# Attention sums through TensorE, expert outputs produced turned, and GpSimd in the expert loop and the norms

**Profiler page.** One profiled execution on the slowest core, in us unless ns is written; L12 is line 12 of the kernel. 1 busy time (PEld: TensorE's weight loads), 2 busy tenths in 40 slices (PEclk: granted clock), 3 DMA queues, 4 the chain that ended last, 5 costly groups with the idle time before them and its releaser, 6 DMA issues. The chain is left out here.

```text
span 621.3 us, 8870 instructions
## 1 busy us (share of the span) xinstructions
PE 482.0 (78%) x3148; PEld 326.0 (52%) x3150; DVE 422.4 (68%) x1240; ACT 278.1 (45%) x627; POOL 114.6 (18%) x65
## 2 busy tenths in 40 slices
PE   5555858899718978998998987767848899785866
PEld 3334644344405557687786786424435347564635
DVE  4658951999682368869779786549964576569553
ACT  2347624465313745483673542247732332254331
POOL 1005523555280000000000000168600000101000
PEclk9767985999856789999999998879975899976769
DMA  8500000000000000000000000000010000000001
GB/s 333 225 0 2 1 1 0 1 2 1 2 1 1 1 1 0 1 2 1 1 2 1 1 1 2 0 1 2 1 36 1 0 1 1 1 1 1 1 1 34
DMA packets 5055, 10.27 MB, mean 17 GB/s; under 512 B 530, under 2 KB 3730, under 8 KB 4628
## 3 DMA queue, kind: packets, MB, share of 16 engines
q1 hardware_dynamic: 5012, 9.71, 4.2%
HBM read 9.19 MB, written 0.52 MB: 16 GB/s over the span
## 5 line engine op out<-in xcount | busy, mean ns | idle before, releaser
L938 PE MATMUL bank<-HT,pack 128*128 128x256 f32 x128 | 41.1, 417 | 9.4 <-DVE scratch L972 4.9
L215 PE MATMUL bank<-pack,H 128*128 128x128 f32 x56 | 16.7, 436 | 36.7 <-DVE H L202 36.5
L1299 POOL TENSOR_TENSOR KT<-scratch 128x512 f32<-128x512 f32 x2 | 2.5, 1265 | 216.7 <-DVE scratch L1290 216.7
L1030 DVE TENSOR_REDUCE rowmax<-bank 128x8 f32<-128x512 f32 x32 | 22.0, 686 | 26.6 <-PE bank L1151 26.4
L1177 PE MATMUL bank<-scratch,probsT 128*128 128x128 f32 x256 | 35.2, 282 | 1.8 <-ACT probsT L1227 1.1
L1177 PEld LDWEIGHTS bank<-scratch,probsT 128*128 128x128 f32 x256 | 32.7, 194 | 6.9 <-issue 3.7
L753 ACT ACTIVATE probs<-probs 128x512 f32<-128x512 f32 x32 | 19.6, 630 | 35.1 <-DVE probs L802 35.1
L797 DVE TENSOR_REDUCE rowmax<-bank 128x8 f32<-128x512 f32 x32 | 20.8, 683 | 20.7 <-PE bank L649 20.7
L1151 PE MATMUL bank<-KBD,scratch 128*128 128x128 f32 x256 | 33.8, 275 | 0.0
L215 PEld LDWEIGHTS bank<-pack,H 128*128 128x128 f32 x56 | 9.6, 178 | 45.1 <-issue 31.0
L1233 ACT COPY QT<-bank 128x256 f32<-128x256 f32 x32 | 11.9, 373 | 46.0 <-PE bank L1159 46.0
(11 more groups left out here) (322 smaller groups left out, 1232.4 us busy)
## 6 DMA issues: line engine op xcount, KB each, us to landing
pack<-in_pack SPq DMA_DIRECT2D x1, 2048.0 KB, 10.8
pack<-in_pack SPq DMA_DIRECT2D x1, 1736.0 KB, 15.3
pack<-in_pack SPq DMA_DIRECT2D x1, 1163.5 KB, 18.2
pack<-in_pack SPq DMA_DIRECT2D x1, 576.5 KB, 5.3
X<-in_x SPq DMA_DIRECT2D x1, 512.0 KB, 4.4
ctxT<-in_ctxt SPq DMA_DIRECT2D x1, 512.0 KB
pack<-in_pack SPq DMA_DIRECT2D x1, 512.0 KB, 11.6
QT<-in_ctx SPq DMA_DIRECT2D x1, 512.0 KB
```

Of the source, the lines that this page charges most:

```text
L215: ins = pe.transpose(bank[banks[t // 4]][:, P * (t % 4):P * (t % 4) + P], src(t), ident)
L938: ins = pe.matmul(out[:, 0:2 * P], W("e_k" if kind == "K" else "e_q", P * i, P), HT[:, 2 * P * q:2 * P * q + 2 * P], start=True, stop=True)
L1030: o.link(v.tensor_reduce(m, scores, AX.X, ALU.max))
```

**Old kernel.**

- Median of 3 runs: 621.99 us (621.5 to 623.11)
- Profiled execution: 623.08 us, span 621.3 us, mean granted clock 0.879
- Busy: PE 482.0 us, DVE 422.4, ACT 278.1, POOL 114.6

**Reference program.**

```python
x = x + tanh(g_xattn[0]) * L0_xattn(layernorm(x), ctx)
x = x + tanh(g_ffn[0])   * L0_ffn(layernorm(x))      # product keys
x = x + tanh(g_xattn[1]) * L1_xattn(layernorm(x), ctx, ctx, positions, mask)
x = x + tanh(g_ffn[1])   * L1_ffn(layernorm(x))      # experts that are attentions
x = x + tanh(g_xattn[2]) * L2_xattn(layernorm(x), ctx)
x = x + tanh(g_ffn[2])   * L2_ffn(layernorm(x))
x = x + tanh(g_xattn[3]) * L3_xattn(ctx, layernorm(x))
x = x + tanh(g_ffn[3])   * L3_ffn(layernorm(x))

# L1_xattn, 16 heads of 8
scores = Q @ K.T * 8**-0.5 - slope[h] * (query_pos - key_pos)   # then the mask
e = exp(scores - max(scores)); attn = e / (1 + sum(e)); out = (attn @ V) @ W_o.T
# L2_xattn, 16 heads of 8: rotary positions, plain softmax
attn = softmax(Q @ K.T * 8**-0.5); out = (attn @ V) @ Wo.T
# L1_ffn: a router picks 2 of 8 experts for a token; expert e is self-attention, 16 heads of 8
p = softmax((x @ qw[e].T + qb[e]) @ (x @ kw[e].T + kb[e]).T * 8**-0.5)
out += gate[e] * ((p @ (x @ vw[e].T + vb[e])) @ ow[e].T + ob[e])
```

**Modification.**

- Norms: GpSimd adds epsilon and raises to the power -0.5, in place of ScalarE's root and VectorE's reciprocal.
- Attentions: the keys are spread over 8 columns of heads instead of 16, by GpSimd alone and for all 8 tiles ahead, and a score product contracts 64 rows instead of 128. The probabilities are not scaled; TensorE sums the turned ones with a matrix of ones, in 16 further instructions a tile, and VectorE multiplies the outputs (128x128) by the reciprocal of those sums. One step of the pipeline goes. In L1 the position bias of the second half of the heads is added by VectorE instead of by a product with the identity.
- Expert units: GpSimd scales the probabilities by reciprocal sum times gate before they are turned. The value product has its operands swapped, so that its output is turned already; VectorE multiplies it by the mask of chosen experts (`pick_t`), GpSimd adds the two slots. The four turns of the output and ScalarE's copy of them go.

```diff
+        def norm_pool(g, n):
             for j in range(2):
-                a.wait_ge(var_ready, 2 * n + j + 1)
-                a.activation(rstd[:, 4 * j:4 * j + 4], MV[:, 4 * j:4 * j + 4, 1], ACT.Sqrt, bias=W("eps"))\
-                    .then_inc(std_ready, 1)
+                half = slice(4 * j, 4 * j + 4)
+                g.wait_ge(var_ready, 2 * n + j + 1)
+                g.tensor_scalar(shifted[:, half], MV[:, half, 1], EPS, None, ALU.add).then_inc(own_pool, 1)
+                g.wait_ge(own_pool, 2 * n + j + 2)
+                g.tensor_tensor(rstd[:, half], shifted[:, half], minus_half[:, 0:4], ALU.pow).then_inc(std_ready, 1)
+            g.wait_ge(std_ready, 2 * n + 2)
...
-                    pe.wait_ge(a_kbd[0], g + 1)
-                    pe.wait_ge(a_kbd[1], g + 1)
+                    pe.wait_ge(a_kbd, g + 1)
                     q0 = P * (g % RING_Q)
+                    if g > 0:
+                        pe.wait_ge(a_sub, 2 * g - 1)
+                    if A.biased:
+
+                        pe.matmul(bank[S_BANK[0]][:, :], ident,
+                                  bias1[:, i, 0:8, :].rearrange("p h k -> p (h k)"), start=True, stop=False)
+                    if g > 0:
+                        pe.wait_ge(a_sub, 2 * g)
+                    for b in range(2):
+                        for half in range(2):
+
+                            rows = slice(SEQ * half, SEQ * half + SEQ)
+                            ins = pe.matmul(bank[S_BANK[half]][SEQ * b:SEQ * b + SEQ, :],
+                                            QT[rows, q0 + SEQ * b:q0 + SEQ * b + SEQ],
+                                            A.keys[rows, i, b].rearrange("p h k -> p (h k)"),
+                                            start=not A.biased or half == 1, stop=True)
+                            if b == 1:
+                                ins.then_inc(a_s, 1)
...
-                            ins = pe.matmul(bank[O_BANK][V_COLS * (j // 2):V_COLS * (j // 2 + 1), SEQ * b:SEQ * b + SEQ],
-                                            VMu[:, g % RING_V, b, j, :], PTB[:, at:at + SEQ],
-                                            start=(j % 2 == 0), stop=(j % 2 == 1))
+                            pe.matmul(bank[O_BANK][V_COLS * (j // 2):V_COLS * (j // 2 + 1), SEQ * b:SEQ * b + SEQ],
+                                      VMu[:, g % RING_V, b, j, :], PTB[:, at:at + SEQ],
+                                      start=(j % 2 == 0), stop=(j % 2 == 1))
+
+                    if A.biased:
+                        pe.matmul(bank[O_BANK][:, P:2 * P], W("ones", rows=1), W("ones", rows=1),
+                                  start=True, stop=False)
+                    for j in (0, 2, 4, 6, 1, 3, 5, 7):
+                        at = 1024 * (g % 2) + P * j
+                        ins = pe.matmul(bank[O_BANK][V_COLS * (j // 2):V_COLS * (j // 2 + 1), P:2 * P],
+                                        W("sum_cols", V_COLS * (j % 2), V_COLS), PTB[:, at:at + P],
+                                        start=(j % 2 == 0 and not A.biased), stop=(j % 2 == 1))
...
-                    for half in range(2):
-                        v.wait_ge(a_exp, 2 * g + half + 1)
-                        v.tensor_reduce(sums[half], probs[:, 8 * half:8 * half + 8], AX.X, ALU.add)\
-                            .then_inc(a_sum, 1)
-                    for half in range(2):
-                        v.wait_ge(a_sum, 2 * g + half + 1)
-                        if A.biased:
-                            o.link(v.tensor_scalar(sums[half], sums[half], 1.0, None, ALU.add))
-                        v.reciprocal(sums[half], sums[half]).then_inc(a_inv, 1)
-                    v.wait_ge(a_inv, 2 * g + 1)
-                    v.tensor_scalar(r, sums[0], gated, None, ALU.mult).then_inc(a_r, 1)
-                    v.wait_ge(a_inv, 2 * g + 2)
-                    v.scalar_tensor_tensor(probs[:, 8:16], probs[:, 8:16], gated,
-                                           sums[1][:, :, None].to_broadcast([P, 8, SEQ]), ALU.mult, ALU.mult)\
-                        .then_inc(a_norm[1], 1)
...
+                        if A.biased and half == 1:
+                            o.link(v.tensor_tensor(scores, scores, bias1[:, i, 8:16, :], ALU.add))
                         v.tensor_reduce(m, scores, AX.X, ALU.max).then_inc(a_max, 1)
-                    if g >= 2:
-                        v.wait_ge(a_t, 2 * (g - 1))
-                    for half, (probs, scores, m) in enumerate(parts):
+                        if g >= 2 and half == 0:
+                            v.wait_ge(a_t, 2 * (g - 1))
                         v.wait_ge(a_max, 2 * g + half + 1)
                         v.tensor_tensor(probs, scores, m[:, :, None].to_broadcast([P, 8, SEQ]),
                                         ALU.subtract).then_inc(a_sub, 1)
+                i = s - lead_pv
+                if 0 <= i < A.n:
+
+                    g = A.first + i
+                    v.wait_ge(a_pv, g + 1)
+                    v.reciprocal(inverse, bank[O_BANK][:, P:2 * P]).then_inc(a_inv, 1)
+                    v.wait_ge(a_inv, g + 1)
+                    if g >= 2:
+                        v.wait_ge(a_out, g - 1)
+                    v.tensor_tensor(OTB[:, P * (g % 2):P * (g % 2) + P], bank[O_BANK][:, 0:P], inverse, ALU.mult)\
+                        .then_inc(a_ots, 1)
 
         def attend_pool(gp, A):
-            for s in range(A.n + lead_n):
-                i = s - 1
-                if 0 <= i < A.n:
-
-                    g = A.first + i
-                    if A.rope:
-                        gp.wait_ge(rope_k, 2)
-                    else:
-                        gp.wait_ge(a_k, g + 1)
-                    if g >= RING_K:
-                        gp.wait_ge(a_s, 2 * (g - RING_K + 1))
-                    keys = KT[:, P * (g % RING_Q):P * (g % RING_Q) + P].rearrange("p (b k) -> p b k", b=2)
-                    shape = [P, 2, POOL_HEADS, SEQ]
-                    gp.tensor_tensor(A.keys[:, g % RING_K, :, 0:POOL_HEADS, :], keys[:, :, None, :].to_broadcast(shape),
-                                     W("head_rows", 0, POOL_HEADS)[:, None, :, None].to_broadcast(shape), ALU.mult)\
-                        .then_inc(a_kbd[0], 1)
-                i = s - lead_n
-                if 0 <= i < A.n:
-
-                    g = A.first + i
-                    gp.wait_ge(a_r, g + 1)
-                    at = 1024 * (g % 2)
-                    probs = PB[:, at:at + HALF].rearrange("p (h k) -> p h k", h=8)
-                    r = rsum[:, 8 * (g % 2):8 * (g % 2) + 8]
-                    gp.tensor_tensor(probs, probs, r[:, :, None].to_broadcast([P, 8, SEQ]), ALU.mult)\
-                        .then_inc(a_norm[0], 1)
+            for i in range(A.n):
+
+                g = A.first + i
+                if A.rope:
+                    gp.wait_ge(rope_k, 2)
+                else:
+                    gp.wait_ge(a_k, g + 1)
+                keys = KT[:, P * (g % RING_Q):P * (g % RING_Q) + P].rearrange("p (b k) -> p b k", b=2)
+                shape = [P, 2, PAIRS_H, SEQ]
+                gp.tensor_tensor(A.keys[:, i], keys[:, :, None, :].to_broadcast(shape),
+                                 W("head_rows")[:, None, :, None].to_broadcast(shape), ALU.mult)\
+                    .then_inc(a_kbd, 1)
...
+                    total, inv = rsum[:, 8 * (u % 2):8 * (u % 2) + 8], rsum[:, 16 + 8 * (u % 2):24 + 8 * (u % 2)]
+                    v.wait_ge(m_exp, u + 1)
+                    o.link(v.tensor_reduce(total, pair_p[u % 3].rearrange("p (h k) -> p h k", h=8), AX.X, ALU.add))
+                    o.link(v.reciprocal(inv, total))
+                    if u == 0:
+                        v.wait_ge(m_gpc, 1)
+                    if u >= 2:
+                        v.wait_ge(m_norm, u - 1)
+                    at = TILES * (u // 2 % 2) + u // 4
+                    v.tensor_scalar(pair_w[u % 2], inv, pair_gates[:, at:at + 1], None, ALU.mult).then_inc(m_w, 1)
...
-                    here = slots_summed(u)
-                    v.wait_ge(m_mtc, u + 1)
-                    v.tensor_tensor(here, bank[3 + u % 2][:, :].rearrange("p (h s k) -> p h s k", h=4, s=2)[:, :, 1],
-                                    here, ALU.add).then_inc(m_both, 1)
-                if s >= 7 and s % 4 == 3:
-                    t = s // 4 - 1
+                    b = u // 2
+                    v.wait_ge(m_pv, u + 1)
+                    if u >= 2:
+                        v.wait_ge(m_both, u - 1)
+                    v.tensor_tensor(pair_o[u % 2].rearrange("p (h s k) -> p h s k", h=4, s=2),
+                                    bank[3 + u % 2][:, :].rearrange("p (h s k) -> p h s k", h=4, s=2),
+                                    pick_t[:, :, SEQ * b:SEQ * b + SEQ][:, None].to_broadcast([P, 4, 2, SEQ]),
+                                    ALU.mult).then_inc(m_om, 1)
+                if s >= 8 and s % 4 == 0:
+                    t = s // 4 - 2
                     v.wait_ge(m_y, t + 1)
```

(168 more changed lines are left out.)

60 lines of the change are left out of this document (10 added, 50 removed).

**Forecast.** The prediction took TensorE and VectorE to bound the kernel together where the change acts. Savings of 15 (expert units), 7 (L1 attention), 6 (L2 attention) and 8 us (norms) made 36 off 622: 586 us, range 567 to 606.

**After the run.** The kernel now needs 5.4% less time.

The changed kernel takes 588.38 us (median of 4 runs, 587.4 to 589.46) against 621.75 us (4 runs): 33.4 us less, ratio 0.946, 95% interval 0.9436 to 0.9484.

What follows compares the result with a forecast made beforehand.

Steps and rivals of the forecast that it cites:

- L1 attention: L1 attention tiles: VectorE would need about 5 us, TensorE some 6.5 of 7.38; 0.9 us a tile saved, 7 us over 8.
- the norms: Norms: VectorE's 10.8 us wait for ScalarE's root and 3.7 us of reciprocals go, GpSimd operations take some back; 8 us saved.
- L2 attention: L2 attention, without the L1 stall: about 0.6 us a tile saved, with the shorter pipeline about 6 us.
- Expert units: Expert units: four turns fewer on TensorE, about 0.5 us a unit, 16 us over 32 units; counted as 15 us.
- The way to the slower side: Expert units: GpSimd holds up VectorE's small operations, costing 70 us, kernel near 656 us; held unlikely, slower by over 0.3% 0.04.

**Why the prediction was right, and which of its steps missed.**

The forecast was 586 us (567 to 606) and the measurement 588.38 us. That the number came so near is partly luck: the misses of the sum offset each other. The L1 attention gave twice what was counted, the norms nearly nothing.

**The main cause.** The largest part is the L1 attention, 15.5 of the 33.7 us between the traces: there the change shortens two engines' rounds (the work of an engine for one tile) that had been nearly equal. Before, a tile took 7.38 us. VectorE was busy all that time, 2.39 us of it in an addition on 8 columns that was held while GpSimd spread keys. With GpSimd's work made small in the later tiles of the kernel before, the addition fell to 0.16 us, but the period only to 7.04 us, now TensorE's; the kernel gained 4.8 us. With TensorE relieved of one bias product instead, the period stayed and the ratio was 0.9983 (0.9962 to 1.0004). The change does both: no sum and no addition is left on VectorE's side, and TensorE drops one bias product and packs the scores. Then 6.12 us a tile are left, TensorE's: with the bias product put back on TensorE the tile takes 6.98 us and the kernel 592.22 us. The clock is no rival here: its mean over these tiles was 0.98 before and 0.99 after. The other large part is the expert layer, 14.5 us: 8.6 in the 32 units, 4.8 ahead of them and 1.1 behind.

**L1 attention, forecast 0.9 us a tile and 7 us in all.** The mechanism was right: TensorE bounds it afterwards. The size was off. TensorE's round was estimated at 6.5 us, from one bias product less and the sum products more, and is 6.12. The eight score instructions, of 64 rows and 64 columns each, take 1.09 us together, where two groups of four with 128 rows took 1.08 us each. The Trainium skill, page TensorEngine Tiling (Array Packing), section Tiling Modes, says that 64x64 tiling gives four independent tiles that can work at once; the trace agrees. An estimate from the starts in the traces: the bias product and the packing each take about 1 us off TensorE's 7.04, and the ones and sums bring about 1 back (129.83 to 130.81). The second miss is the start: the first tiles were taken at the steady difference. Between VectorE's first maximum over the scores of the first tile and that of the last lie 53.1 us before (104.73 to 157.84) and 38.5 after (106.97 to 145.51), 2.1 us a tile less.

**L2 attention, forecast 6 us.** It gave 7.5 us in the traces. A tile goes from 4.81 us (5.07 where an update of x stands in it) to 4.09 (4.16), 0.7 to 0.9 us where 0.6 was forecast, and the pipeline ends 1.4 us sooner behind the last tile's scores.

**Expert units, forecast 15 us, counted as TensorE's four turns at 0.5 us a unit.** This step failed, though the layer's total came out near: the 32 units gave 8.6 us. With four turns a unit added back the kernel took 591.53 us, 3.2 more, and plain units, those without projections between their steps, stayed at 3.20 us where they have no output product. There the bound was VectorE, busy without a gap for 3.47 us before and 3.20 after: it lost a 0.41 us addition, and 0.27 of it came out. The forecast also passed over a move, the output product of a tile from ahead of a unit's scores to behind them. Put back, it left VectorE idle for 2.96 us, and the kernel took 594.94 us, 6.6 more. That is its price in the changed kernel, where the product in its old place also waits for GpSimd; among plain units it cost 1.98 us before the change, 3.06 put back and 1.19 behind the scores. So these two figures do not add up to a sum of causes, and how the 8.6 us divide is open: VectorE's sum and reciprocal also moved ahead of the row maximum, which no run tried alone. The reading failed where a busy share of 111 in 120 us was taken for the bound of every unit.

**Routing, counted under the norms.** Up to the first unit the expert layer gained 4.8 us (57.3 to 52.5 us). Of these 2.6 lie ahead of the router's norm: half of the layer's first norm now runs before GpSimd's fills begin, four products in 1.11 us where they took 6.80 beside them. In the router's norm VectorE's wait fell from 5.0 to 1.28 us, but the logits come no sooner after it (16.2 us before, 16.1 after), since VectorE then waits 10.58 us for TensorE instead of 6.80. The other 2.1 lie behind the logits. There, too, the norms matter: with them back on ScalarE that stretch is 20.8 us, with them on GpSimd 17.1. The clock goes along: from the router's norm to the first unit its mean is 0.80 before, 0.87 after and 0.76 with the norms back.

**Norms, forecast 8 us.** This step failed. With all norms back on ScalarE the kernel took 589.46 us, 1.1 more, within the spread. The waits and reciprocals that go were read off, but not the price of what comes. The power on four columns takes 1.04 us on GpSimd, and a half needs it after a 0.23 us addition. From the first activity of the root to VectorE's first product, a norm with a table load of ScalarE took 1.84 us before (596.30 to 598.14) and takes 1.38 now (563.02 to 564.40). One without a load took 0.55 us (543.74 to 544.29) and takes 1.38 too (508.06 to 509.44). In the traces the expert layer is 7.6 us shorter with the norms on GpSimd than with them on ScalarE, but the L0 attention is 2.0 us longer and the L2 attention 1.8, the latter in a stretch that differs as much between other runs of the same code there.

**The way to the slower side,** that GpSimd would hold VectorE's small operation in every unit, did not come: it takes 0.23 us in each of the 32 units. As argued, GpSimd's work of the previous unit is over by then; none of it runs beside that operation.

Open: why stretches outside the changed loops differ by 1 to 4 us between runs of nearly the same code. Length and granted clock go together there: the L2 attention took 60.5 us at a mean clock of 0.89 in the changed kernel and 57.6 at 0.94 with the bias product back on TensorE, and the stretch of L3 between the last two norms 50.6 at 0.83 with GpSimd's spreads made small in the kernel before, 52.5 at 0.75 in that kernel unchanged, 55.0 at 0.73 in the changed one, and 57.3 at 0.70 with the bias product back. What sets the clock there was not tried.

**What to carry to other kernels.**

Where two engines' rounds in a loop are nearly equal, undoing one cost tells little: take one away at a time, look at the period, and count on the gain only down to the next round. A busy share over many steps doesn't name the bound; the distances between the same instruction in successive steps show how long a step is, and a step in which an engine has no gap names it. A wait that goes is worth only what the next wait leaves of it. Where a long product has slack, put it behind the one that another engine waits for.

**What the runs showed of the hardware.**

- Some VectorE operations did not end until the GpSimd operation beside them had ended. An 8-column addition on VectorE took 2.39 us beside a 2.77 us GpSimd operation and 0.12 to 0.16 us without it. It is the same with fills: in the changed kernel four 128x128 products of the expert layer's norm take 7.27 us beside two fills; the four ahead of them take 1.11 us, beside GpSimd's short operations on four columns.

```profile
161.79 1.11 DVE L202 TENSOR_SCALAR H<-X,mean_var,rstd 128x128 f32<-128x128 f32 x4 [1.28 <-POOL rstd L211]
163.12 7.27 DVE L202 TENSOR_SCALAR H<-X,mean_var,rstd 128x128 f32<-128x128 f32 x4 [0.22 <-POOL rstd L211]
...
163.15 7.10 POOL L1195 MEMSET KBD<- 64x4096 f32 x2
```

  The Trainium skill, page GPSIMD Engine Reference, section Key points, says that GpSimd shares its SBUF interfaces with VectorE and contends with its two-port modes and two-input operations. The trace shows such contention, 6.2 us of it here (7.27 less 1.11); it does not show the mode of these operations.
- A power on 128x4 took GpSimd 1.04 us in most of 22 cases, an addition on the same shape 0.23 us.
- A reciprocal grows with its width on VectorE: 0.20 us on 8 columns, 0.95 us on 128, where a product of two 128-column operands took 0.29 us.
